# Token rows kept in token order and gathered per slot, instead of scattered into slot order

## What was changed

Residual and normalised rows (512 floats, not gated) are written to DRAM in token order by three plain DMAs. VectorE builds two tables: for each token a one-hot of its row within the slot, and a one-hot of its slot times the token's number and times its gate. Their product on TensorE, summed over the eight tiles, gives for every slot and row the token's number and its gate (`IX`). GpSimd gathers each slot's rows by that index. The gate is applied in the slot: as the scale of ScalarE's SiLU, and as a second factor in VectorE's product of the two halves. The shared expert's first four scatters move ahead of the gathers, the zeroing of `xs_dram` goes, and TensorE runs the last half of the shared down-projection after slot 0's transposes.

```diff
+            tok_rows = tok_dram.rearrange("(t p) d -> p t d", p=P)
+            sp.wait_ge(norm_ready, TB * NB + TB)
+            sp.dma_start(tok_rows[:, 0:TB, :], row_sb[:, 0:TB, :]).then_inc(tok_written, 16)
             sp.wait_ge(post_filled, post.filled("U03"))
             load_wgu((E - 2,))
-            sp.wait_ge(scattered, 16 * NT)
-                sp.dma_start(xin[:, s % 5, :], xs_dram[s * P:s * P + P, :]).then_inc(xin_loaded[s % 5], 16)
+            for t in range(TB, NT, 2):
...
+                sp.dma_start(tok_rows[:, t:t + 2, :], row_sb[:, t:t + 2, :]).then_inc(tok_written, 16)
...
-            pool.wait_ge(slots_zeroed, 32)
-            pool.wait_ge(pos_ready, 1)
-            for t in range(NT):
-                pool.wait_ge(gated_ready, t + 1)
-                pool.indirect_dma_start(xs_dram, bass.IndirectOffsetOnAxis(pos_u[:, t:t + 1], 0),
-                                        row_sb[:, t, :], None).then_inc(scattered, 16)
-            pool.wait_ge(xin_loaded[1], 16)
-            for t in range(NT):
+            def gather_rows(s):
+                pool.indirect_dma_start(xin[:, s % 5, :], None, tok_dram,
+                                        bass.IndirectOffsetOnAxis(token_u[:, s:s + 1], 0)).then_inc(xin_loaded[s % 5], 16)
+            def scatter_shared(t):
                 pool.wait_ge(post_act, post.emptied(f"DN{t // TB}{t % TB // 2}", "A"))
                 pool.indirect_dma_start(ysh_dram, bass.IndirectOffsetOnAxis(pos_u[:, t:t + 1], 0),
                                         ysh_sb[:, t, :], None).then_inc(ysh_scattered, 16)
+            pool.wait_ge(slots_zeroed, 16)
+            pool.wait_ge(pos_ready, 1)
+            for t in range(TB):
+                scatter_shared(t)
+            pool.wait_ge(tok_written, 48)
+            pool.wait_ge(post_dve, post.emptied("IX", "D"))
+            for s in range(5):
+                gather_rows(s)
+            for t in range(TB, NT):
+                scatter_shared(t)
...
-                step(pool.tensor_scalar(dest_u[:, s:s + 1], rows[:, 2 * D:ROW], -1.0, float(NT * P), ALU.mult, ALU.add))
...
+                if s + 5 < SLOTS:
+                    gather_rows(s + 5)
...
-            def gated():
-                dve.wait_ge(gate_ready, 1)
-                for t in range(NT):
-                    dve.tensor_scalar(tok_sb[:, t, :], tok_sb[:, t, :], gate[:, t:t + 1], None, ALU.mult) \
-                        .then_inc(gated_ready, 1)
+            def holders():      # VectorE
+                dve.wait_ge(pos_ready, 1)
+                dve.wait_ge(consts_ready, 2)
+                step(dve.tensor_tensor(reached[:, :, :], pos_f[:, :].unsqueeze(2).to_broadcast([P, NT, 16]),
+                                       slot_at[:, :].unsqueeze(1).to_broadcast([P, NT, 16]), ALU.is_ge))
+                settle()
+                step(dve.tensor_reduce(slot_f[:, :], reached[:, :, :], AX.X, ALU.add))
+                step(dve.tensor_tensor(in_slot[:, :, :], reached[:, :, 0:SLOTS], reached[:, :, 1:SLOTS + 1], ALU.subtract))
+                settle()
+                step(dve.scalar_tensor_tensor(out=row_f[:, :], in0=slot_f[:, :], scalar=-float(P), in1=pos_f[:, :],
+                                              op0=ALU.mult, op1=ALU.add))
+                dve.wait_ge(gate_ready, 1)
+                for n, value in enumerate((token_no, gate)):
+                    step(dve.tensor_tensor(held[:, :, n, :], in_slot[:, :, :],
+                                           value[:, :].unsqueeze(2).to_broadcast([P, NT, SLOTS]), ALU.mult))
+                settle()
+                dve.tensor_tensor(in_row[:, :, :], row_no[:, :].unsqueeze(1).to_broadcast([P, NT, P]),
+                                  row_f[:, :].unsqueeze(2).to_broadcast([P, NT, P]), ALU.is_equal).then_inc(held_ready, 1)
+            def take_index():
...
+                step(dve.tensor_scalar(unused[:, :], bank[:, 0:SLOTS], 0.0, float(NT * P + 1), ALU.is_equal, ALU.mult))
+                step(dve.tensor_scalar(token_u[:, :], bank[:, 0:SLOTS], -1.0, 0.0, ALU.add, ALU.max))
+                step(dve.tensor_copy(gate_s[:, :], bank[:, SLOTS:2 * SLOTS]))
+                settle()
+                dve.scalar_tensor_tensor(out=dest_u[:, :], in0=bank[:, 0:SLOTS], scalar=-1.0, in1=unused[:, :],
+                                         op0=ALU.add, op1=ALU.add).then_inc(post_dve, 1)
...
             routing()
-            gated()
             slots()
+            holders()
             shared_units(1, [0])
-            shared_units(1, [1, 2, 3])
+            shared_units(1, [1])
+            take_index()
+            shared_units(1, [2, 3])
...
-                dve.tensor_tensor(h_sb[:, s % 2, :], ps[:, post.bank(name), :], silu_sb[:, s % 2, :], ALU.mult) \
+                dve.scalar_tensor_tensor(out=h_sb[:, s % 2, :], in0=ps[:, post.bank(name), :], scalar=gate_s[:, s:s + 1],
+                                         in1=silu_sb[:, s % 2, :], op0=ALU.mult, op1=ALU.mult).then_inc(post_dve, 1)
...
+            def holders():      # TensorE
+                bank = enter_post("IX")
+                pe.wait_ge(held_ready, 1)
+                for t in range(NT):
+                    last = mm(bank[:, 0:2 * SLOTS], in_row[:, t, :], held[:, t, :, :].rearrange("p n s -> p (n s)"),
+                              t == 0, t == NT - 1)
+                last.then_inc(post_filled, 1)
...
-            hidden(1, [1, 2, 3])
+            hidden(1, [1])
+            holders()
+            hidden(1, [2, 3])
             down(1, 0)
-            down(1, 1)
...
             slot_xT(0)
+            down(1, 1)
             slot_half(0, 0)
```

More of the change, by code:

```diff
@@ L85, in at @@
             return nc.alloc_sbuf_tensor_at(name, shape, dt, offset=BASE + offset)
-        ROW = 2 * D + 1
-        row_sb = at("row_sb", [P, NT, ROW], F32, -32)
+        ROW = 2 * D
+        row_sb = at("row_sb", [P, NT, ROW], F32, 0)
         x_sb = row_sb[:, :, 0:D]
         tok_sb = row_sb[:, :, D:2 * D]
-        left_sb = row_sb[:, :, 2 * D]
         tT_hi = at("tT_hi", [P, KC, NT * P], F32R, 16 * KB)
@@ L137, in build_block @@
         sel = at("sel", [P, 4, 4, P], F32R, 176 * KB)
-        zero_sb = at("zero_sb", [P, ROW], F32, 112 * KB)
+        zero_sb = at("zero_sb", [P, D], F32, 112 * KB)
         bv_bc = at("bv_bc", [P, D], F32, 185 * KB)
@@ L168, in build_block @@
         orec = little("orec", [P, 16], F32, 4)
+        row_no = little("row_no", [P, P], F32, 4)
+        slot_at = little("slot_at", [P, 16], F32, 4)
+        token_no = little("token_no", [P, NT], F32, 4)
         assert BASE + small[0] <= 229344, small[0]
@@ L193, in build_block @@
         own_f = little("own_f", [P, 16], F32, 4)
-        dest_u = little("dest_u", [P, 16], U32, 4)
+        dest_u = little("dest_u", [P, SLOTS], U32, 4)
+        token_u = little("token_u", [P, SLOTS], U32, 4)
+        gate_s = little("gate_s", [P, SLOTS], F32, 4)
+        unused = little("unused", [P, SLOTS], F32, 4)
+        row_f = little("row_f", [P, NT], F32, 4)
+        slot_f = little("slot_f", [P, NT], F32, 4)
         own_u = little("own_u", [P, 16], U32, 4)
         assert small[0] <= 136 * KB, small[0]
+        small[0] = 136 * KB
+        reached = little("reached", [P, NT, 16], F32, 4)
+        in_slot = little("in_slot", [P, NT, SLOTS], F32, 4)
+        held = little("held", [P, NT, 2, SLOTS], F32, 4)
+        assert small[0] <= 140 * KB, small[0]
+        in_row = at("in_row", [P, NT, P], F32, 128 * KB)
         ps = ctx.enter_context(nc.psum_tensor("ps", [P, 8, 512], F32))
@@ L203, in build_block @@
         t_ps = ps[:, 7, :]
-        xs_dram = nc.dram_tensor("xs_dram", (SLOTS * P, ROW), F32).ap()
+        tok_dram = nc.dram_tensor("tok_dram", (NT * P, ROW), F32).ap()
         ysh_dram = nc.dram_tensor("ysh_dram", (SLOTS * P, D), F32).ap()
@@ L252, in build_block @@
         gate_ready = sem("gate_ready")
-        gated_ready = sem("gated_ready")
         pos_ready = sem("pos_ready")
         owner_ready = sem("owner_ready")
-        scattered = sem("scattered")
+        held_ready = sem("held_ready")
+        tok_written = sem("tok_written")
         wsl_hi_ready = sem("wsl_hi_ready")
@@ L318, in build_block @@
         post_units += hidden_units(1, [0])[:1] + [("RK", "D")] + hidden_units(1, [0])[1:]
-        post_units += hidden_units(1, [1, 2, 3]) + down_units(1)
-        post_units += [("xt0", "AD"), ("g0", "A"), ("u0", "D"), ("xt1", "AD")]
+        post_units += hidden_units(1, [1]) + [("IX", "D")] + hidden_units(1, [2, 3]) + down_units(1)[:1]
+        post_units += [("xt0", "AD")] + down_units(1)[1:] + [("g0", "A"), ("u0", "D"), ("xt1", "AD")]
         for s in range(SLOTS):
@@ L380, in _ @@
             sp.wait_ge(zero_ready, 1)
-            for rows, width in ((xs_dram, ROW), (ysh_dram, D)):
-                sp.dma_start(rows.rearrange("(s p) d -> p s d", p=P),
-                             zero_sb[:, 0:width].unsqueeze(1).to_broadcast([P, SLOTS, width])).then_inc(slots_zeroed, 16)
```

(47 more changed lines are left out.)

## What the kernel has to compute

```python
x = x + layernorm(attention(layernorm(x)))            # causal, 16 heads of 16
t = layernorm(x).reshape(1024, 256)
logits = t @ router_w.T                               # 8 experts
gate = sigmoid(max(logits)); expert = argmax(logits)  # top_k = 1
xs = t * gate
routed[i] = (silu(xs[i] @ wg[e]) * (xs[i] @ wu[e])) @ wd[e]   # e = expert[i]
shared = (silu(t @ sg) * (t @ su)) @ sd
out = x + layernorm(routed + shared)
```

## The kernel as it stood

| what | value |
|---|---|
| timed, median of 3 | 303.22 us (303.15 to 304.83) |
| span of the profiled execution | 301.9 us |
| TensorE busy | 256.9 us (85%) |
| VectorE busy | 205.8 us (68%) |
| ScalarE busy | 159.8 us (53%) |
| GpSimd busy | 105.3 us (35%) |
| mean granted TensorE clock | 0.956 of full speed |
| DMA | 32.97 MB, 109 GB/s on average |

### One profiled run, no edit

How to read it: one execution, slowest core, us unless ns; L and a number is a source line. 1 busy time by engine, 2 the same in 40 slices (tenths; PEclk the granted TensorE clock), 3 DMA queues, 4 the chain that set the end, 5 groups by cost and what they waited for, 6 DMA issues and landing times.

```text
span 301.9 us, 4628 instructions
## 1 busy us (share of the span) xinstructions
PE 256.9 (85%) x1545; PEld 196.1 (65%) x1545; DVE 205.8 (68%) x421; ACT 159.8 (53%) x236; POOL 105.3 (35%) x157
## 2 busy tenths in 40 slices
PE   0669899987999999998889799945879999999940
PEld 0559667654665665674678697844758888888830
DVE  2885766786666775568657828633649999999840
ACT  1313488877565565778461554461645757475400
POOL 1920000001322232335411100724626767676762
PEclk9959999999999999999799989995999999999996
DMA  7899991000744728000196300456213323232100
GB/s 244 185 83 134 134 259 44 4 3 1 257 143 167 279 48 323 3 2 0 12 350 198 115 25 2 171 108 211 103 53 92 109 70 117 66 104 70 53 25 0
DMA packets 20095, 32.97 MB, mean 109 GB/s; under 512 B 1880, under 2 KB 12904, under 8 KB 20072
## 3 DMA queue, kind: packets, MB, share of 16 engines
q1 hardware_dynamic: 17104, 27.28, 34.2%
q0 software_dynamic: 1744, 4.20, 4.5%
q10 hardware_dynamic: 1224, 1.19, 1.2%
HBM read 22.43 MB, written 11.02 MB: 111 GB/s over the span
## 4 chain that ended last, share of the span: by engine, by line
PE 54%; DVE 18%; POOL 9%; DMA 6%; issue 6%; ACT 5%; DVEq 0%; ACTq 0%; POOLq 0%
PE ps L1176 45%; PE ps L1318 5%; POOL rstd L473 4%; POOL xs_dram L547 2%; DVE row_sb L802 2%; DMA xs_dram<-row_sb,pos_u 2%; DVE wsl_lo L1143 2%; DMA row_sb<-L_attn_x 2%; DMA ysh_dram<-ysh_sb,pos_u 1%; DVE stats L792 1%; PE ps L1328 1%; DVE h_sb L1106 1%; PE ps L1345 1%; POOL out L565 1%; ACT pT L619 1%
## 5 line engine op out<-in xcount | busy, mean ns | idle before, releaser
L876 DVE TENSOR_REDUCE rmax<-ps 128x1 f32<-128x512 f32 (+3 forms) x88 | 54.1, 638 | 20.5 <-PE ps L1176 18.5
L519 POOL TENSOR_SCALAR_AFFINE_SELECT pT<-pT 128x512 f32<-128x512 f32 (+1 forms) x40 | 22.0, 552 | 104.5 <-ACT pT L619 104.5
L619 ACT ACTIVATE pT<-ps 128x1024 f32<-128x1024 f32 x40 | 40.7, 1026 | 26.5 <-PE ps L1176 26.5
L1143 DVE TENSOR_TENSOR wsl_lo<-wgu_sb,wsl_hi 128x1024 fp32r<-128x1024 f32 x30 | 37.9, 1270 | 2.6 <-ACT wsl_hi L742 2.6
L473 POOL TENSOR_TENSOR rstd<-var_e,mhalf 128x1 f32<-128x1 f32 (+1 forms) x21 | 26.7, 1271 | 34.6 <-DVE var_e L798 26.6
L646 ACT ACTIVATE silu_sb<-ps 128x512 f32<-128x512 f32 x23 | 13.7, 597 | 43.3 <-PE ps L1176 43.3
L1176 PE MATMUL ps<-wsl_hi,xinT_hi 128*128 128x512 f32 x60 | 28.0, 467 | 4.1 <-DVE xinT_lo L1136 3.2
L742 ACT ACTIVATE wsl_hi<-wgu_sb 128x1024 fp32r x30 | 30.3, 1065 | 1.5 <-issue 1.5
L1176 PE MATMUL ps<-wdn_sb,rhT 128*128 x120 | 28.4, 380 | 0.9 <-ACT rhT L646 0.9
L1176 PEld LDWEIGHTS ps<-wdn_sb,rhT 128*128 128x128 f32 x120 | 22.6, 189 | 4.7 <-issue 1.2
L1318 PE MATMUL ps<-pT,v_sb 128*32 128x512 f32 (+3 forms) x256 | 22.0, 441 | 2.7 <-POOL pT L519 2.3
(11 more groups left out here) (174 smaller groups left out, 610.7 us busy)
## 6 DMA issues: line engine op xcount, KB each, us to landing
wgu_sb<-L_ffn_w_gate_up SPq DMA_DIRECT2D x8, 1024.0 KB, 6.1
wdn_sb<-L_ffn_w_down SPq DMA_DIRECT2D x8, 512.0 KB, 7.7
xs_dram<-zero_sb SPq DMA_DIRECT2D x1, 3847.5 KB, 33.8
xin<-xs_dram SPq DMA_DIRECT2D x15, 256.5 KB, 2.8
ysh_dram<-zero_sb SPq DMA_DIRECT2D x1, 1920.0 KB, 38.2
ysh_in<-ysh_dram SPq DMA_DIRECT2D x15, 128.0 KB, 2.2
row_sb<-L_attn_x SPq DMA_DIRECT2D x2, 512.0 KB, 6.4
sgu_raw<-L_ffn_shared_gate_up SPq DMA_DIRECT2D x1, 1024.0 KB, 5.0
```

What stands on the lines that cost most here:

```text
L519: pool.affine_select(out=view, in_=view, compare_op=ALU.is_ge, fill=0.0, base=0, pattern=pattern, channel_multiplier=-1).then_inc(causal_d ...
L619: act.activation(pT[:, u, :], st_ps[n % 2].rearrange("p i c -> p (i c)"), ACT.Exp, scale=SCALE) \
L876: dve.tensor_reduce(rmax[:, g % 2, c:c + 4 * (len(heads) - 1) + 1:4], m_ps[n % 2][:, 0:w * len(heads)].rearrange("p (h c) -> p h c", c=w), ...
L1143: dve.tensor_tensor(wsl_lo[s % 2][:, :, cols], owned_half(e, half), wsl_hi[s % 2][:, :, cols].bitcast(F32), ALU.subtract).then_inc(wsl_lo_ ...
```

## Expected

The prediction took the kernel, where the change acts, to be bound by a round trip through DRAM, not by an engine. It summed 303.2 - 9.5 + 2.5 - 0.5 to about 295.7 us and predicted 296.0 us, 291.5 to 301.5.

## Measured

Run time went up by 2.8%.

The changed kernel took 311.76 us (median of four runs, 311.36 to 312.64) against 303.47 us for the kernel before on the same chip (303.15 to 304.83). The ratio on record is 1.0285, with a 95% interval of 1.0248 to 1.0322 (the quotient of these two medians is 1.0273): about 8.3 us slower. The prediction was 296.0 us (291.5 to 301.5), faster.

What follows compares the result with a forecast made beforehand.

Steps and rivals of the forecast that it cites:

- what a gather costs in the loop: In the slot loop, GpSimd issues ten more gathers; one issue costs 0.96 us and a gap of 0.30.
- The winning back: In the slot loop, GpSimd's power operation shortens from 1.55 us towards 0.58, partly recovering its late start.
- The 2.5 us in the sum: Loss over ten slots from GpSimd's extra gathers, 0.15 to 0.4 us a slot after the partly recovered late start.
- the gain ahead of the loop: Before the slot loop, slot 0's output comes at 213 us instead of 222.80, a gain of 9.5 us.
- the round trip of the rows through DRAM: Before slot 0, TensorE waits for the eighth row scatter, 5.43 us, and the read back, 2.71 us; the change removes the scatters.
- the 3 us forecast: Ahead of the gathers, VectorE's one-hot and TensorE's wait and float32 product add about 3 us to the path.
- The last slots: At the end of the slot loop, the last slots gain 0.5 us.
- The way to the other side: GpSimd's extra 1.0 us a slot shows in full over ten slots and the table costs TensorE 3 us more: about 306 us.

## Afterwards

### Why the prediction was wrong

**The main cause.** The change moves the fetch of a slot's rows from SyncE to GpSimd, inside a loop in which GpSimd was already full (its only wait for another engine was 0.53 us in a slot of 5.1 us): ten gathers, each issued between the output's scatter and the next slot's power operation. A slot went from 5.12 us (before: four slots from 229.36 to 249.85, 5.12 us each) to 6.22 us, about 11 us over ten slots. The spans agree: from slot 0's output to the end it is 90.2 us instead of 79.1, and the output itself came 2.1 us earlier, which makes the 9.0 us between the two profiled executions. With those ten gathers replaced by plain reads from SyncE (of other tokens' rows), and all else as changed, the kernel took 301.43 us, ratio 0.9939 to the kernel before, where the changed kernel had 1.0285. With ten such gathers added to the kernel before, and nothing else, it took 317.28 us in its one run, instead of 302.54.

**The step that failed first: what a gather costs in the loop.** The prediction took 0.96 us and a gap of 0.30 for one issue, from rows outside the loop, and said that a late start of GpSimd's power operation (`rstd`) would win most of it back, so that 0.15 to 0.4 us a slot was left, 2.5 us in all. The winning back happened: the power operation fell from 1.55 to 0.61 us. But it had been long because it began beside VectorE's subtraction of 1.23 us (the low halves of the next weights, `wsl_lo`), and now the gather begins there. It is held in its place: 2.04 us instead of 0.96. The cost of the collision had moved to the new instruction and was counted as saved. With the subtraction cut to 0.42 us the same gather took 1.22 us, a slot 5.42 us and the kernel 303.82 us. So of the 1.1 us that a slot gained, about 0.8 us were the collision and 0.3 us the issue itself. The 2.5 us in the sum were nearly right for a gather that little holds (about 3 us over ten slots), and were 11 us here.

The Trainium skill, in the page "SBUF — State Buffer", section "Who interferes with whom", says that a VectorE instruction with two inputs in SBUF contends with a GpSimd instruction that reads SBUF, and that the one that comes second is blocked until the first is done. The trace agrees for the power operation (0.57 to 0.61 us clear of the subtraction, 1.46 to 1.55 us beside it) and, in this kernel, for the issue of a gather as well (0.96 and 2.04 us). Of the descriptors (the list of addresses) that GpSimd writes when it issues a DMA, the same section infers that such a VectorE instruction does not hold them up; the gather here was held, and the measurement decides.

**The second step that failed: the gain ahead of the loop.** The prediction put slot 0's output at 213 us instead of 222.80, and counted 9.5 us of that as gain (the two times lie 9.8 apart); it came at 220.71, 2.1 us earlier. What it said of the round trip of the rows through DRAM held: the scatters' 5.43 us and the read's 2.71 us left the chain, and TensorE's first wait of the slots is no longer for a DMA. Four things took the rest of the gain back; worked out from the rows below, their shares come to an estimate of 7.7 us, where 7.4 are missing.

- ScalarE's copy of the last half of the shared result stands ahead of slot 1's weights and waits for TensorE. That held slot 1 for a wait of 2.21 us, followed by matmuls at half clock (0.57 granted from 214 to 218 us). With the two swapped, the wait was 1.00 us, the clock 1.00, slot 0's output came at 217.32 us and the kernel took 307.9 us, ratio 1.0151. The order is worth about 1.2 us of this and the clock about 1.6. With VectorE's subtraction cut short the wait was 2.21 us too and the clock stayed at 1.00, so it is not shown that the wait causes the half clock. The prediction had followed TensorE's new order and not ScalarE's.
- The index table (the product of the two one-hots) cost TensorE 1.08 us of waiting and 1.8 us of product, about the 3 us forecast, but the matmuls behind it then ran at half clock until about 197 us (0.63 us apiece instead of 0.39). By the starts, 0.43 against 0.23 us over eight matmuls, that is about 1.6 us.
- TensorE stands for 1.08 us of "issue" before slot 0's transposes. In the program only the reading of the slots' owners into registers stands there, besides waits that had been met; the profile does not name it, so this is argued. Before, it would have lain inside the wait of 6.03 us for the rows; now it shows.
- The router's logits come 2.2 us later (184.03 against 181.81). In the profiled execution TensorE ran at half clock from 156 to 159 us. Of the four profiled kernels with the changed front three show it (logits at 183.42 to 184.03 us) and one does not (182.22); the two with the old front do not (181.81 and 181.79). So about 0.4 us come without it, and the rest is not shown to come from the change.

**What was right.** The last slots, which issue no gather, take 3.69 us (298.70 to 302.39) instead of 4.03 us, most of it the index conversion (0.27 us from start to start) that is gone. The way to the other side that the prediction named, GpSimd's extra work showing in full at 1.0 us a slot, is the one that happened in size (1.1 us), though not by a power operation that stayed long: what that gave back, the gather lost. It was priced at 306 us because it kept 6.5 of the 9.5 us ahead of the loop.

Not tried: the gather issued at another point of GpSimd's order, clear of both subtractions, and a front without the half-clock stretches.

### What to carry to other kernels

An engine whose steps fill the loop's period is charged for every instruction added to it, whatever its share of the span: GpSimd was busy for 35% of the whole, and had no room in the loop. When an instruction is long because of what runs beside it, find the other one; moving it does not remove the cost but hands it to whatever now stands in that place, so price a new instruction by where it will start, not by a row from a quiet stretch. And when one engine's order is changed, follow the order of the engines that empty its buffers as well.

### What was not expected of the hardware

A GpSimd gather of 128 rows of 2 KB takes 0.95 to 1.0 us to issue in a quiet stretch (four of the five ahead of the loop), 2.04 us when a VectorE subtraction of 1.23 us with both inputs in SBUF starts just before it, and 1.22 us when that subtraction is 0.42 us long. The issue is lengthened by what the subtraction lasts less 0.15 us in both cases (1.08 of 1.23 and 0.26 of 0.42, to within 0.01 us), so it looks held and not slowed. TensorE's granted clock fell to half (the 1.2 GHz level) behind a wait of 2.21 us, and behind one of 1.08 us that the index table's narrow product followed; the matmuls after them paid for it. The first is not a rule: behind the same wait of 2.21 us it stayed at full speed (the 2.4 GHz level) in the run with the short subtraction.
